# Routing ahead of the first maxima, expert operands written on diagonals, and another pattern of expert steps

## What was changed

The gates are made with one product on VectorE instead of two on GpSimd; ScalarE and VectorE swap the two halves of the tokens after the transposition instead of before. The merged tokens are now made ahead of the first maxima, and the first three quanta stand between the maxima of pair 0, ahead of step 0. The other 29 stand in steps 0 to 34, all but steps 8, 13, 18, 23, 28 and 33. Both operands are kept zero outside a diagonal: the old diagonal is cleared, the new one copied. The GELU stands later in its step and up to two steps later.

```diff
-STEP_OF = QUANTUM
+FIRST_QUANTA = QUANTA[:3]
+LATER_STEPS = [s for s in range(len(STEPS) - SETS) if s % SETS != 3 or s == 3]
+STEP_OF = dict(zip(QUANTA[len(FIRST_QUANTA):], LATER_STEPS))
...
-GELU_AT = {STEPS[STEP_OF[1, G, 1] + 1]: G for G in range(GROUPS)}
+TURNED_IN = {G: STEPS.index(x) for x, G in TURN_AT.items()}
+GELU_AT = {STEPS[min(STEP_OF[1, G, 1] + 3, TURNED_IN[G] - 1)]: G for G in range(1, GROUPS)}
...
+        def diagonal(first, n):
+            return slice(first, first + (n - 1) * (E + 1) + 1, E + 1)
...
 # GpSimd
-            pool.wait_ge(ex_done, 1)
-            pool.tensor_tensor(L, L, Ls, ALU.mult).then_inc(masked, 1)
...
-            pool.wait_ge(w_half, 1)
-            for u in range(2):
-                op = pool.tensor_tensor(halves(W)[:, :, u, :], halves(Lr)[:, :, u, :], halves(Ls)[:, :, 1 - u, :], ALU.add)
-            op.then_inc(w_ready, 1)
+            pool.wait_ge(merged_read, 1)
+            pool.memset(hm[:, :, :, :, :], 0.0).then_inc(hm_cleared, 1)
...
 # ScalarE
+            act.wait_ge(gates_turned, 1)
+            for u in range(2):
+                op = act.activation(crossed[head(u), :], pM[head(1 - u), 0:NT * E], ACT.Copy, scale=half[head(1 - u), 1:2])
+            op.then_inc(gates_crossed, 1)
...
 # VectorE
             def turn(G):
                 dve.wait_ge(gh_turned, G + 1)
-                dve.tensor_tensor(hm[:, :, :, :, :].rearrange("p c j e m -> p (c j) e m"),
-                                  pF[:, 0:2 * P128].rearrange("p (a m) -> p a m", m=E).unsqueeze(2).to_broadcast([P128, 8, GE, E]),
-                                  own_expert[:, G * GE:(G + 1) * GE, :].unsqueeze(1).to_broadcast([P128, 8, GE, E]),
-                                  ALU.mult).then_inc(hm_done, 1)
+                rows = hm[:, :, :, :, :].rearrange("p c j e m -> p (c j) (e m)")
+                if G:
+                    dve.memset(rows[:, :, diagonal(GE * (G - 1), GE)], 0.0)
+                else:
+                    dve.wait_ge(hm_cleared, 1)
+                dve.tensor_copy(rows[:, :, diagonal(GE * G, GE)],
+                                pF[:, 0:2 * P128].rearrange("p (a m) -> p a m", m=E)[:, :, GE * G:GE * (G + 1)]).then_inc(hm_done, 1)
 
             def experts_operand(l):
                 if l >= 2:
                     dve.wait_ge(slot_used, 2 * QUANTUM[1, (l - 2) // 2, (l - 2) % 2] + 2)
-                dve.tensor_tensor(mq[:, l % 2, :, :, :], mT[:, :, :].unsqueeze(2).to_broadcast([P128, KT, 2, E]),
-                                  own_expert[:, 2 * l:2 * l + 2, :].unsqueeze(1).to_broadcast([P128, KT, 2, E]),
-                                  ALU.mult).then_inc(mq_done, 1)
+                rows = mq[:, l % 2, :, :, :].rearrange("p c u m -> p c (u m)")
+                if l >= 2:
+                    dve.memset(rows[:, :, diagonal(2 * (l - 2), 2)], 0.0)
+                dve.tensor_copy(rows[:, :, diagonal(2 * l, 2)], mT[:, :, 2 * l:2 * l + 2]).then_inc(mq_done, 1)
...
+            def gates():
+                dve.wait_ge(ex_done, 1)
+                dve.wait_ge(route, 4)
+                dve.tensor_tensor(W, Lx, Ls, ALU.mult).then_inc(w_ready, 1)
...
             largest()
+            choose()
+            gates()
             rope(("q", 0, 0))
-            choose()
+            gate_scale()
+            dve.wait_ge(gates_crossed, 1)
+            dve.scalar_tensor_tensor(WT[:, :, :].rearrange("p t e -> p (t e)"), pM[:, 0:NT * E], half[:, 0:1], crossed,
+                                     ALU.mult, ALU.add).then_inc(gates_read, 1)
             rope(("k", 0, 1))
+            dve.wait_ge(mg_done, 1)
+            dve.wait_ge(route, 5)
+            dve.tensor_scalar(mg, pM[:, 0:C], rtotal[:, :], None, ALU.mult).then_inc(mg_kept, 1)
             low(("k", 0, 0))
-            dve.wait_ge(const_made, 2)
-            gate_scale()
+            dve.wait_ge(merged, 1)
+            dve.tensor_copy(mT[:, :, :].rearrange("p k e -> p (k e)"), pM[:, 0:KT * E]).then_inc(merged_read, 1)
+            dve.wait_ge(merged_read, 1)
+            dve.wait_ge(const_made, 3)
+            experts_operand(0)
+            experts_operand(1)
+            dve.wait_ge(mask_made, 2)
+            for x in FIRST_SHARED[:4]:
+                shared(x)
             low(("k", 0, 1))
-            dve.wait_ge(mask_made, 2)
-            for x in FIRST_SHARED[:10]:
+            experts_operand(2)
+            dve.wait_ge(const_loaded, CONSTS * 16)
+            experts_hidden(0)
+            experts_operand(3)
+            for x in FIRST_SHARED[4:10]:
                 shared(x)
...
 # TensorE
             def shared(x):
...
-                if x in FIRST_SHARED[1:]:
+                if x in FIRST_SHARED:
                     pe.wait_ge(cos_done, 2)
-                if bank is pX:
-                    pe.wait_ge(moe_read, GROUPS + 1)
+                    pe.wait_ge(merged_read, 1)
...
-            warm(28, pO)
+            warm(40, pO)
...
+            fill(FIRST_FILLS[7])
+            pe.wait_ge(mg_kept, 1)
+            pe.wait_ge(quarters_made, 3)
+            for k in range(KT):
+                mm = pe.matmul(pM[:, k * E:(k + 1) * E], mg[:, k * P128:(k + 1) * P128], quarters[:, :], start=True, stop=True)
+            mm.then_inc(merged, 1)
+            pe.wait_ge(cos_done, FIRST_ROPES)
+            for x in FIRST_SHARED[:2]:
+                shared(x)
+            quantum(FIRST_QUANTA[0], 0)
+            quantum(FIRST_QUANTA[0], 1)
+            for x in FIRST_SHARED[2:4]:
+                shared(x)
+            quantum(FIRST_QUANTA[1], 0)
+            quantum(FIRST_QUANTA[1], 1)
+            for x in FIRST_SHARED[4:]:
+                shared(x)
+            quantum(FIRST_QUANTA[2], 0)
+            quantum(FIRST_QUANTA[2], 1)
             for s, (P, g) in enumerate(STEPS):
```

More of the change, by code:

```diff
@@ L211, in attend @@
         W = L
+        Lx = OT[:, 0:2, :].rearrange("p a q -> p (a q)")
         own_gates = sb("own_gates", [P128, QN])
@@ L228, in attend @@
         mg = hm[:, 0, 2:4, :, :].rearrange("p a b e -> p (a b e)")
+        crossed = hm[:, 1, 0:2, :, :].rearrange("p a b e -> p (a b e)")
         gh = sb("gh", [P128, 2, Q4])
@@ L236, in attend @@
         mask = sb("mask", [P128, BANK], BF16)
-        own_expert = sb("own_expert", [P128, E, E], BF16)
         sel = sb("sel", [P128, QT])
@@ L295, in attend @@
         ex_done = sem("ex_done")
-        masked = sem("masked")
         w_half = sem("w_half")
@@ L301, in attend @@
         gates_read = sem("gates_read")
+        gates_crossed = sem("gates_crossed")
         merged = sem("merged")
         merged_read = sem("merged_read")
+        hm_cleared = sem("hm_cleared")
         quarters_made = sem("quarters_made")
@@ L387, in shared_bank @@
                 return (pM, pO)[SHARED[x] % 2]
-            return pX if x[:2] == ("max", PAIRS - 1) and x[2] >= 3 and x[3] else pM
+            return pM
         def shared_before(x):
@@ L479, in _ @@
                 pool.tensor_tensor(quarters[:, :], quarters[:, :], ident[:, j * E:(j + 1) * E], ALU.add).then_inc(quarters_made, 1)
[L480 to L483, removed]
+            pool.memset(mq[:, :, :, :, :], 0.0).then_inc(const_made, 1)
             pool.wait_ge(const_loaded, CONSTS * 16)
@@ L512, in _ @@
                 if (P, g) == (0, 1):
-                    pool.wait_ge(w_ready, 1)
-                    pool.tensor_copy(own_gates[:, :].rearrange("p (t r) -> p t r", t=NT), halves(W)[:, :, 0, :]).then_inc(own_kept, 1)
+                    pool.wait_ge(w_half, 1)
+                    pool.tensor_tensor(own_gates[:, :].rearrange("p (t r) -> p t r", t=NT), halves(Lr)[:, :, 0, :],
+                                       halves(Ls)[:, :, 0, :], ALU.add).then_inc(own_kept, 1)
                 if (P, g) == (PAIRS - 1, 0):
@@ L627, in _ @@
             load_weights(("v", 1))
+            scaled_logits(0)
             act.activation(table_use[:, :], one[:, 0:1], ACT.Exp)
+            scaled_logits(1)
+            weights_high(("qk", 1))
+            act.wait_ge(route, 2)
+            act.activation(Lx, L, ACT.Exp, bias=nmax[:, :], accum_out=total[:, :]).then_inc(ex_done, 1)
+            keep_values(("v", 0, 0))
+            keep_values(("v", 0, 6))
+            high(("k", 0, 0))
+            act.wait_ge(w_lo, 3)
+            load_weights(("qk", 2))
+            keep_values(("v", 0, 2))
+            act.wait_ge(gates_turned, 1)
+            for u in range(2):
+                op = act.activation(crossed[head(u), :], pM[head(1 - u), 0:NT * E], ACT.Copy, scale=half[head(1 - u), 1:2])
+            op.then_inc(gates_crossed, 1)
+            again(("k", 0, 0))
+            keep_values(("v", 0, 4))
+            high(("q", 0, 0))
+            again(("q", 0, 0))
+            high(("k", 0, 1))
+            again(("k", 0, 1))
+            act.wait_ge(route, 6)
+            act.wait_ge(w_ready, 1)
+            act.activation(halves(Lr)[:, :, 0, :], halves(W)[:, :, 0, :], ACT.Copy, scale=half_gate[:, 0:1])
```

(54 more changed lines are left out.)

## The program it belongs to

```python
xn = _layernorm(x, axis=-1)                       # x: 4 x 1024 x 256
x = x + attention(xn) + ffn(xn)

# attention: 16 heads of 64, rotary positions on q and k, causal softmax, output projection Wo
# ffn: 32 experts, each takes its 8 strongest tokens of a sequence
logits = jnp.einsum('bsd,ed->bse', x, gate_w) + gate_b
probs = jax.nn.softmax(logits, axis=-2)
vals, idx = top_k(probs, 8)                       # over the tokens, for each expert
merged = jnp.einsum('bked,bke->bed', tok, vals)   # tok: the 8 chosen tokens
h = gelu(concatenate([merged, 1]) @ w1)           # 32 x 257 x 1024
o = concatenate([h, 1]) @ w2                      # 32 x 1025 x 256
out = zeros_like(x).at[flat_idx].add(o * vals)
```

## The kernel as it stood

| | us |
|---|---|
| Median of 3 runs | 340.41 (339.65 to 341.78) |
| Profiled execution, time | 339.7 |
| Profiled execution, span of the slowest core | 337.9 |
| PE busy | 288.8 |
| VectorE busy | 245.3 |
| ScalarE busy | 165.9 |
| GpSimd busy | 169.6 |

### One profiled run, no edit

How to read it: one execution, slowest core, us unless ns; L and a number is a source line. 1 busy time by engine, 2 the same in 40 slices (tenths; PEclk the granted TensorE clock), 3 DMA queues, 4 the chain that set the end, 5 groups by cost and what they waited for, 6 DMA issues and landing times.

```text
span 337.9 us, 6327 instructions; the slowest of 8 cores (332.4 to 337.9 us)
## 1 busy us (share of the span) xinstructions
PE 288.8 (85%) x2332; PEld 192.9 (57%) x2332; DVE 245.3 (73%) x456; ACT 165.9 (49%) x232; POOL 169.6 (50%) x137
## 2 busy tenths in 40 slices
PE   8696399749889988979888978998999979859995
PEld 8685146435545754556556644775466536635883
DVE  2869986664768788895798579768876776783755
ACT  4687604463485157651567148625753645334220
POOL 5137906640745367534833583348533844292760
PEclk9799558896999999999999999999999989996999
DMA  7569202676999999999999999999999991200001
GB/s 207 166 203 301 90 0 65 209 255 201 230 302 297 321 296 288 323 339 344 340 330 280 308 309 301 313 302 312 315 318 300 303 312 42 53 1 2 0 0 64
DMA packets 13422, 75.52 MB, mean 224 GB/s; under 512 B 1744, under 2 KB 2896, under 8 KB 5072
## 3 DMA queue, kind: packets, MB, share of 16 engines
q1 hardware_dynamic: 11232, 70.00, 66.5%
q10 hardware_dynamic: 2160, 5.11, 4.9%
HBM read 74.58 MB, written 0.52 MB: 222 GB/s over the span
## 4 chain that ended last, share of the span: by engine, by line
PE 47%; DVE 26%; DMA 14%; issue 6%; ACT 6%; POOL 1%; ACTq 0%; SPq 0%; DVEq 0%
DMA ring<-in_w 11%; PE pX L1132 11%; PE pM L1084 6%; PE pO L1147 6%; PE pF L1033 6%; DVE K L349 4%; PE pB L1058 4%; PE pF L1021 4%; DMA qk_raw<-in_wqk 2%; PE pA L1058 2%; DVE pM L777 2%; DVE rcp L852 2%; DVE hm L802 2%; DVE Q L794 2%; DVE parts L780 2%
## 5 line engine op out<-in xcount | busy, mean ns | idle before, releaser
L462 POOL TENSOR_TENSOR acc<-acc,PT 128x896 f32<-128x896 f32 (+6 forms) x56 | 77.6, 1386 | 104.4 <-ACT PT L559 102.4
L777 DVE CUSTOM_DVE_ANT_0 pM<-pM,mask 128x256 f32<-128x256 f32 (+1 forms) x58 | 32.6, 563 | 34.3 <-PE pM L1084 34.2
L1084 PE MATMUL pM<-K,Q 128*128 128x256 f32 (+1 forms) x102 | 36.4, 405 | 20.1 <-DVE K L349 7.5
L440 POOL TENSOR_TENSOR swap<-swap,sin 128x512 f32<-128x512 f32 x23 | 29.4, 1277 | 39.3 <-DVE swap L753 39.3
L559 ACT ACTIVATE PT<-pA 128x1024 f32<-128x1024 f32 (+1 forms) x16 | 14.7, 918 | 57.4 <-PE pA L1063 52.6
L1033 PE MATMUL pF<-xT,wqk 128*128 128x512 f32 x132 | 36.2, 410 | 7.5 <-DVE hm L802 7.5
L1084 PEld LDWEIGHTS pM<-K,Q 128*128 128x128 f32 x102 | 18.4, 205 | 32.5 <-issue 20.9
L1132 PE MATMUL pX<-ring,mq 128*32 128x256 f32 x512 | 34.9, 411 | 2.3 <-DMA ring<-in_w 2.2
L559 ACT ACTIVATE PT<-pB 128x1024 f32<-128x1024 f32 (+1 forms) x16 | 14.7, 919 | 44.9 <-PE pB L1063 44.9
L1132 PE MATMUL pX<-ring,hm 128*32 128x256 f32 x512 | 32.5, 395 | 3.4 <-DVE gh L820 2.2
L443 POOL TENSOR_TENSOR rot<-rot,swap 128x512 f32<-128x512 f32 x23 | 32.7, 1420 | 1.8
(11 more groups left out here) (184 smaller groups left out, 525.6 us busy)
## 6 DMA issues: line engine op xcount, KB each, us to landing
ring<-in_w SPq DMA_DIRECT2D x64, 1024.0 KB, 9.7
qk_raw<-in_wqk ACTq DMA_DIRECT2D x7, 256.0 KB, 5.9
v_raw<-in_wv ACTq DMA_DIRECT2D x4, 256.0 KB, 6.6
xn<-in_wo ACTq DMA_DIRECT2D x1, 1024.0 KB, 11.5
xn<-in_xp SPq DMA_DIRECT2D x1, 512.0 KB, 5.9
xn<-in_xp ACTq DMA_DIRECT2D x1, 512.0 KB, 6.0
cos<-in_rot_cos SPq DMA_DIRECT2D x1, 512.0 KB, 7.6
sin<-in_rot_sin SPq DMA_DIRECT2D x1, 512.0 KB, 8.7
```

Source lines behind the costliest of these rows:

```text
L440: pool.tensor_tensor(turned, turned, table(sin, f), ALU.mult).then_inc(sin_done, 1)
L462: pool.tensor_tensor(a, a, exps_of(P, g)[:, :, at:at + tile_width(j)], ALU.add).then_inc(acc_done, 1)
L777: op = dve.tensor_tensor_reduce(scores, scores, mask[:, BANK - w:BANK], -1.0, -USED, ALU.add, ALU.min, dst)
L1084: mm = pe.matmul(bank[:, at:at + w], Q1[:, pair % 2, h, i * P128:(i + 1) * P128], K1[:, pair % 2, h, k0:k0 + w], start=True, stop=True)
```

## Measured

The kernel now needs 4.7% less time.

The changed kernel takes 323.3 us, the kernel before 340.03 us on the same chip: ratio 0.9526, 95% interval 0.9475 to 0.9577. By the ratio that is 16.1 us less (4.7%), where 8 us had been forecast. One of four executions of the changed kernel took 348.65 us, with the cores of one die at a clock of 0.80 to 0.88; it is left out of the ratio. In the profiled execution the spans of the cores lie between 316.7 and 321.6 us, with mean granted clocks between 0.960 and 0.978.

A forecast was written before the change was run, and what follows sets the result against it. It took VectorE to bound the opening and TensorE the steps, with DMA engines near their limit. Its terms summed as 340.4 + 3.6 - 11.6 = 332.4 us; it forecast 332 us, 322 to 341 us at 8 in 10.

The forecast's parts named there:

- the term for the hidden operand: In the steps: diagonal writes replace a 1.09 us multiplication on the chain, saving some 0.7 us six times, 4 us.
- The duration of the write: In the steps: writing an eighth of the hidden operand's elements instead of multiplying should save some 0.7 us each time.
- The quanta: In the steps: three of 32 expert quanta leave, each 1.86 us on the chain, giving 5.6 us.
- The steps of pair 0 and the last pair stay as long as they were: In the first and last pairs of steps: no change in length.
- The opening: Before the first scores: maxima wait for the routed sum, three quanta fit TensorE's idle time; scores 3.6 us later, about 54.
- The rival: Routed sum holds the maxima, scores some 10 us later, only three quanta won: 344.8 us; slower by over 1% given 0.10.
- The ring: In the steps: spreading 29 quanta to step 34 with earlier refills removes most of 3.5 us of ring waits, 2 us.

## Review

### Why the prediction was wrong in size: a wait of TensorE can also cost clock

The direction was right; the size was not: 8 us forecast, 16.1 us measured. The step that failed is the term for the hidden operand, the left operand of an expert's second matmul; a projection on TensorE waits until it is made. The forecast said that each diagonal write saves 0.7 us, six times: 4 us. The term measured 8.5 us alone (the kernel before with the diagonal writes only took 331.31 us, against 339.83) and 13.2 us with the new order (the changed kernel with products in place of the diagonal writes took 336.55 us, against 323.3). **The main cause of the measured outcome is the shorter wait of TensorE for the hidden operand: with products on the new order 13.2 of the 16.1 us are gone again, and 5.5 us of that come back when matmuls of zeros in the wait keep the clock up.**

TensorE's waits for the hidden operand came to 7.5 us before, 2.4 us with the diagonal writes alone, 10.9 us with products on the new order, and 4.0 us after. So the new order makes the wait longer, and the diagonal writes make the new order pay. In the kernel before, these waits were 0.49 to 1.38 us in pairs 1 to 5 and the granted clock was 1.00 there: in these pairs half clock is not what was won, but what the new order would have brought. In pair 6, where the wait was 2.38 us, the clock was 0.94. The forecast added its terms as if they were independent. Alone, the writes gave 8.5 us and the new order 3.3; together they gave 16.1.

- *The duration of the write.* The forecast took it for an eighth of the elements; it is 32 of 1,024 to a partition. The tile's rows, first the product before, then the copy and the clearing after.

```profile
L802 DVE TENSOR_TENSOR hm<-pF,own_expert x8: 1208/1219/1226, 89.5 to 273.4; 128x1024 f32<-128x1024 f32 x8
...
L816 DVE COPY hm<-pF x8: 177/212/215, 60.7 to 273.3; 128x32 f32<-128x32 f32 x8
L813 DVE MEMSET hm<- x7: 85/85/85, 89.8 to 273.3; 128x32 f32 x7
```

  The product took 1.22 us, the copy takes 0.21 us, and on the new order the projection waited 1.68 us with the one and 0.72 us with the other: 0.96 us a pair, not 0.7. The Trainium skill says on the page VectorE: DVE Perf Modes, in the section on the perf-mode tier table, that a tensor_tensor with an operand in PSUM runs at the single rate; the trace agrees, with 1.22 us for 1,024 elements.

- *What came behind the wait.* This was left out. After the longer wait the same projection takes 2.93 us instead of 1.66, and the granted clock of the pair is 0.95 instead of 1.00. With 24 matmuls of zeros put into that wait, and both products kept, the projection took 1.66 us again and the pair 33.2 us; it takes 34.4 us with products and 32.2 us after. So of 2.2 us in such a pair 1.0 is the wait and 1.2 the clock, and the filler alone brought 5.5 us (336.55 to 331.05). The Trainium skill, on the page TensorE: Matmul & The Clock Gate, section What's actually happening, has the throttled clock as the default state, which activity releases, with the two levels at 1.2 and 2.4 GHz. The trace agrees: granted clocks of 0.50 in the opening of the kernel before and of 1.00 in its steps, and 2.93 us against 1.66 us for the same work.

- *The operand of the merged tokens* plays no part that can be seen: with the hidden operand alone back as a product the kernel took 336.41 us, with both 336.55.

- *The quanta* (one is the work of two experts). Forecast: three taken out of the steps, 5.6 us, and 2 us of ring waits, less 3.6 us in the opening: 4.0 us. Measured: 3.3 us for the new order of routing and quanta with products (339.83 to 336.55), about 8 us with diagonals (331.31 to 323.3). With diagonals and routing first kept, but all quanta back in steps 0 to 31, it took 328.87 us. The way there was another one than forecast. Against that run the opening gives 4.0 us away and pair 0 brings 2.4 back. Four quanta in a pair instead of five bring 0.2 to 2.6 us in each of the pairs 1 to 5 on the slowest cores, most in pairs 2 and 3, 5.3 us in all. Two more quanta in pair 6 cost nothing in the end: that pair is 2.2 us longer and the last pair 2.6 us shorter.

- *"The steps of pair 0 and the last pair stay as long as they were"* was wrong: on the slowest cores 46.0 to 42.4 us and 34.2 to 31.5 us. The last pair is 2.7 us shorter in busy time of TensorE, not in idle time: its first scores, sums and values took 2.04, 1.98 and 1.92 us and take 1.20, 1.08 and 1.08. Before, TensorE was idle for most of the 4 us ahead of them (1.17 us busy from 300 to 304); now the last quantum stands there and takes the half clock itself (3.61 us instead of 1.93). Four kernels with no quantum in step 34, the one before among them, had the last pair at 33.7 to 34.2 us on their slowest cores, four with one there at 31.4 to 31.5. Over all cores it took 31.4 to 31.9 us on the 32 with the quantum; of the 32 without, 27 took 32.7 to 34.3 us, and five held a clock of 1.00 all the same and took 31.7 to 32.1. In pair 0 the granted clock rose from 0.85 to 0.91. The new order does that even with products: 0.91 to 0.92 and 42.3 to 42.8 us on all eight cores. With the diagonals alone three of eight cores did it; with the diagonals, the routing first and all quanta in steps 0 to 31 none did (0.85 to 0.88, 43.5 to 44.9 us).

- *The opening.* The number was right, first scores forecast at 54 us and measured at 53.43, but by luck: the reasons were wrong. The maxima were to wait for the routed sum; they began 2.6 us earlier (39.59 to 36.99 us). The three quanta were to fit in TensorE's idle time; they are what it cost. With the routing first and all quanta in steps 0 to 31, the first scores started at 49.46 us, 0.9 us ahead of the kernel before; the three quanta in the opening cost 4.0 us. The rival, a start 10 us later, did not come.

- *The ring.* Its waits went from 3.5 us to none on the slowest core, as forecast, and to at most 0.4 us on the others. They were not the main cause: with the diagonals alone 3.3 us of them remained and 8.5 us were won all the same. With the 29 quanta in succession they were back at 3.6 us and the kernel took 332.79 us.

What stays open: not every wait of 1.7 us was followed by half clock. On the eight cores of two kernels with the hidden operand as a product on the new order (one with the product for the merged tokens too, one without) the wait was 1.67 to 1.70 us in all 80 of the pairs 1 to 5; in 61 of them the granted clock of the pair was 0.90 to 0.95, in 19 it was 1.00. On one core such a pair took 33.46 us, 1 us less than its neighbours at 0.95. In pair 0 the second quantum took 3.34 us before and 1.93 us with the diagonals alone, though the waits ahead of it, for another operand, were 2.46 and 2.45 us. The runs show that the clock mostly falls behind such waits, and that work put into them keeps it, but not what decides in a single case.

### What to carry to other kernels

When a short operation of another engine ends a wait of TensorE, price the wait twice: its own length, and the same matmuls behind it at the other clock level, read as two durations of one line in the trace. Look for pairs of durations (1.66 and 2.93 us for the same six matmuls, 1.93 and 3.3 us for the same quantum) before summing a change. Then read the granted clock of that stretch: in pairs 1 to 5 of the kernel before it was 1.00, and the second price was not due there. A change that takes work out of a stretch can lengthen the waits in it, so two changes that meet at one wait are not to be priced apart: here they gave 8.5 and 3.3 us alone and 16.1 together. Work put into such a gap can keep the clock up: even filler that computes nothing brought 1.2 us in a pair where it had fallen. In the last step ahead of the last pair, a quantum that stands in the gap takes the half clock itself, and the pair behind it is 2.7 us shorter.

### What the runs showed of the hardware

On the new order, a wait 0.96 us longer made pairs 1, 3, 4 and 5 of the slowest core 2.05 to 2.22 us longer, at a granted clock of 0.95 instead of 1.00, and 24 matmuls on zeros in that wait, 1.53 us that compute nothing, took 1.05 to 1.29 us of that off again, at 1.00. In pairs 1 to 5 the kernel before moved 298 to 333 GB/s with the DMA engines at a share of 0.97 to 1.00; after, with four quanta a pair, it is 261 to 309 GB/s at 0.80 to 0.98, and no wait for a ring load is left on the slowest core.
